# Source rows of x: half of the gathers moved from the second node stage to the W1 stage, through a table in memory

**Profile.** The page is one execution under the profiler, slowest core; times in us unless marked ns, Lnnn a source line. Parts: engine busy times, 40 slices in busy tenths (PEclk is TensorE's granted clock), DMA queues, the critical chain, the costliest instruction groups (busy, mean ns, idle before and its releaser), DMA issues. The chain is left out here.

```text
span 4016.2 us, 38903 instructions
## 1 busy us (share of the span) xinstructions
PE 1053.4 (26%) x3174; PEld 663.8 (17%) x3174; DVE 3194.9 (80%) x13787; ACT 1848.5 (46%) x7050; POOL 2351.0 (59%) x2372
## 2 busy tenths in 40 slices
PE   0010100003312552333300331153443343132321
PEld 0000000001102441111100110143343111122221
DVE  7875755279979998999978997897887687887875
ACT  0001224027760226777730775176666587155553
POOL 7747747767720007777711774277777675267776
PEclk9999555556655655666655665566666555555555
DMA  2214420055510114444303451022222343334332
GB/s 58 62 38 122 135 79 1 8 175 147 146 45 15 57 57 111 121 121 120 110 16 157 140 147 51 26 97 96 95 92 93 121 153 114 31 70 72 74 75 47
DMA packets 131745, 350.67 MB, mean 87 GB/s; under 512 B 49389, under 2 KB 53102, under 8 KB 129848
## 3 DMA queue, kind: packets, MB, share of 16 engines
q0 software_dynamic: 75264, 127.10, 15.5%
q1 hardware_dynamic: 54816, 214.97, 14.8%
q10 hardware_dynamic: 1560, 7.68, 0.5%
HBM read 183.43 MB, written 169.17 MB: 88 GB/s over the span
## 5 line engine op out<-in xcount | busy, mean ns | idle before, releaser
L1189 POOL DMA_INDIRECT big<-sums,s_dstart_i x392 | 375.0, 957 | 261.3 <-POOLq L1112 136.5
L1029 POOL DMA_INDIRECT big<-hidden,src_start_i x196 | 187.4, 956 | 381.3 <-POOLq L1265 321.9
L985 DVE TENSOR_TENSOR_SCAN big<-psum,big 128x99 f32<-128x99 f32 x1300 | 331.5, 339 | 35.4 <-ACT big L959 35.2
L2116 POOL DMA_INDIRECT v_y<-mixed,dst_start_i x196 | 188.0, 959 | 158.7 <-POOLq L937 92.5
L1790 POOL DMA_INDIRECT g_x<-in_x,s_gather x196 | 192.7, 983 | 133.5 <-POOLq L937 71.3
L1809 POOL DMA_INDIRECT out_rows<-g_result,s_scatter x196 | 219.4, 1119 | 77.4 <-issue 55.4
L1154 POOL DMA_INDIRECT back<-record,edge_of x196 | 189.9, 969 | 122.9 <-issue 55.5
L1809 POOL DMA_INDIRECT out_rows<-v_result,d_scatter x196 | 197.7, 1009 | 76.9 <-issue 57.3
L873 POOL DMA_INDIRECT gd_ring<-in_x,dst_gather x196 | 185.6, 947 | 97.4 <-issue 58.5
L1851 POOL DMA_INDIRECT big<-mixed_m,src_start_i x196 | 186.8, 953 | 76.2 <-issue 59.4
L592 POOL DMA_INDIRECT big<-in_x,src_gather x196 | 191.3, 976 | 67.8 <-issue 61.2
(11 more groups left out here) (496 smaller groups left out, 6353.8 us busy)
## 6 DMA issues: line engine op xcount, KB each, us to landing
sums<-big SPq DMA_DIRECT2D x14, 1848.0 KB
zn_x<-in_x SPq DMA_DIRECT2D x38, 625.0 KB
out_rows<-zn_result SPq DMA_DIRECT2D x38, 625.0 KB
zc_x<-in_x SPq DMA_DIRECT2D x36, 625.0 KB
out_rows<-zc_result SPq DMA_DIRECT2D x36, 625.0 KB
hidden<-h_hid SPq DMA_DIRECT2D x28, 462.0 KB, 2.5
x_dst<-gd_ring SPq DMA_DIRECT2D x28, 448.0 KB, 2.6
mixed<-g_y SPq DMA_DIRECT2D x28, 448.0 KB, 2.5
```

The lines of the kernel that those rows point to most:

```text
L985: nc.vector.tensor_tensor_scan(column, goes_on, column, 0.0, ALU.mult, ALU.add).then_inc(summed, 1)
L1029: gp.indirect_dma_start(out=big[:, t, :], out_offset=None, in_=B["hidden"], in_offset=bass.IndirectOffsetOnAxis(ap=B["src_start_i"][:, t:t ...
L1189: gp.indirect_dma_start(out=big[:, t, :], out_offset=None, in_=B["sums"][layer], in_offset=bass.IndirectOffsetOnAxis(ap=B["s_dstart_i"][:, ...
L2116: gp.indirect_dma_start(out=ys[c % 2][:, g, :], out_offset=None, in_=B["mixed"], in_offset=bass.IndirectOffsetOnAxis(ap=B["dst_start_i"][: ...
```

**Starting point.**

| | before |
|---|---|
| time, median of 3 | 4019.71 us (4018.46 to 4022.64) |
| profiled execution: time, span | 4017.89 us, 4016.2 us |
| VectorE (DVE) busy | 3194.9 us, 80% |
| GpSimd (POOL) busy | 2351.0 us, 59% |
| ScalarE (ACT) busy | 1848.5 us, 46% |
| TensorE (PE) busy | 1053.4 us, 26% |
| DMA queue fed by GpSimd (q0) | 75264 packets, 127.10 MB |

**Computes.**

```python
def hconv(x, W, att, b, row, col):
    xw = x @ W
    a_i, a_j = (att[:H], att[H:])
    logits = jax.nn.leaky_relu((xw @ a_i)[row] + (xw @ a_j)[col], NEG_SLOPE)
    alpha = segment_softmax(logits, col, N)
    ...
    edge_feat = B_inv[:, None] * jax.ops.segment_sum(alpha[:, None] * xw[row], col, num_segments=N)
    out = D_inv[:, None] * jax.ops.segment_sum(alpha[:, None] * edge_feat[col], row, num_segments=N)
    return out + b
row, col = (hyperedge_index[0], hyperedge_index[1])
out1 = prelu(hconv(x, W1, att1, b1, row, col), prelu_a)
out1 = hconv(out1, W2, att2, b2, row, col) + x
return prelu(out1, prelu_a)
...
x = _layernorm(x + <the above>, axis=-1)
x = _layernorm(x + <edge network>(x), axis=-1)
```

**Patch.** Half of x's rows in source order, those of the odd chunks, are gathered during the W1 stage into a ring of two buffers and stored in `x_src` in memory. The second node stage gathers the even chunks as before and loads each odd chunk from `x_src` with one plain DMA, issued by GpSimd in the same place of its queue.

```diff
+        x_src = dram("x_src", [EP // 2, D])
...
+class SourceRows:
+    def __init__(self, nc, ctx, B):
+        self.nc, self.B = nc, B
+        self.ring = [ctx.enter_context(nc.sbuf_tensor(f"xs_ring{k}", [P, G, D], F32)) for k in range(2)]
+        self.inn, self.kept = ([semaphore(nc, ctx, f"xs_{n}{k}") for k in range(2)] for n in ("in", "kept"))
+    def gather(self, gp):
+        n = C // 2
+        table = self.B["x_src"].rearrange("(p c g) d -> p c g d", c=n, g=G)
+        def keep(k):
+            gp.wait_ge(self.inn[k % 2], 16 * G * (k // 2 + 1))
+            gp.dma_start(table[:, k, :, :], self.ring[k % 2][:, :, :]).then_inc(self.kept[k % 2], 16)
+        for k in range(n):
+            wait(gp, self.kept[k % 2], 16 * (k // 2))
+            for g in range(G):
+                t = (2 * k + 1) * G + g
+                self.nc.gpsimd.indirect_dma_start(
+                    out=self.ring[k % 2][:, g, :], out_offset=None, in_=self.B["x"],
+                    in_offset=bass.IndirectOffsetOnAxis(ap=self.B["s_gather"][:, t:t + 1], axis=0)).then_inc(self.inn[k % 2], 16)
+            if k >= 1:
+                keep(k - 1)
+        keep(n - 1)
+        for k in range(2):
+            gp.wait_ge(self.kept[k], 16 * (n // 2))
...
 (first_rows)
+        sources = SourceRows(nc, ctx, B)
         block = ctx.enter_context(nc.Block())
+        @block.gpsimd
+        def _(gp):
+            sources.gather(gp)
...
 (second_rows)
-                    for n in range(G):
-                        dve.wait_ge(x_in[n], c * 16)
+                    for arrived in (x_in, [x_loaded])[other]:
+                        dve.wait_ge(arrived, (pair + slot) * 16)
                     vec.tensor_tensor(pre[:, :, :], pre[:, :, :], xs[other][:, :, :], ALU.add).then_inc(added, 1)
...
+            table = B["x_src"].rearrange("(p c g) d -> p c g d", c=C // 2, g=G)
             def gather(c):
                 for g in range(G):
-                    wait(gp, x_in[g], 16 * c)
+                    wait(gp, x_in[g], 16 * (c // 2))
                     t = c * G + g
-                    gp.indirect_dma_start(out=xs[c % 2][:, g, :], out_offset=None, in_=B["x"],
+                    gp.indirect_dma_start(out=xs[0][:, g, :], out_offset=None, in_=B["x"],
...
             for c in range(C + 3):
                 if c < C:
                     wait(gp, added, 2 * c - 2)
-                    gather(c)
+                    if c % 2 == 0:
+                        gather(c)
+                    else:
+                        gp.dma_start(xs[1][:, :, :], table[:, c // 2, :, :]).then_inc(x_loaded, 16)
```

More of the change, by code:

```diff
@@ L1596, in second_rows @@
         y_stored, m_stored = [sem(f"y_stored{k}") for k in range(2)], sem("m_stored")
-        x_in = [sem(f"x_in{n}") for n in range(G)]
+        x_in, x_loaded = [sem(f"x_in{n}") for n in range(G)], sem("x_loaded")
         attr_cleared, attr_in, edge_w_in = sem("attr_cleared"), sem("attr_in"), sem("edge_w_in")
```

**Forecast.** GpSimd was taken to bound the second node stage, with VectorE next. Of 65 us of waits, 14 stay, so 51 are saved, and W1 slowing adds 1: 4019.7 − 51 + 1, about 3970 us, range 3955 to 3992.

**Outcome.** New time over old: 0.984, so faster.

| | before | after |
|---|---|---|
| time, median of 4 | 4020.80 us (4018.46 to 4022.64) | 3956.55 us (3954.39 to 3958.14) |
| ratio | | 0.984, 95% interval 0.9823 to 0.9857 |
| profiled execution: time, span | 4017.89 us, 4016.2 us | 3954.39 us, 3952.7 us |
| VectorE (DVE) busy | 3194.9 us | 3193.8 us |
| GpSimd (POOL) busy | 2351.0 us | 2411.5 us |

The change makes the kernel 64 us faster, 1.6%. VectorE does the same work in less time. GpSimd is busy 60 us longer in all: 127 us of new work stand in the W1 stage, and in the second node stage its busy time falls from 412 to 346 us.

A forecast was written before the change was run, and what follows sets the result against it.

The forecast's parts named there:

- VectorE as the next bound: Second node stage: VectorE needs 32 us for a pair of chunks, becomes the bound, and most of 65.1 us of waits can go.
- GpSimd's time for a pair: Second node stage: 21 indirect transfers, 27 us, and one plain load of 1 to 2 us, about 29 us per chunk pair.
- The W1 stage hides the added work: W1 stage: 98 gathers and 14 stores, about 155 us, fit in GpSimd's idle 233 us; VectorE slows 1 us or less.
- A new wait of 14 us at the release of the result buffer: Second node stage, even chunks: seven gathers ahead of z_free's release cost about 1 us every second chunk, 14 us in all.
- The way to a time that is not faster: Second node stage: GpSimd's queue stalls on odd chunks, even gathers stay late, W1 grows; about 4022 us (0.05 same, 0.02 slower).

**Why the prediction was right.**

**The main cause.** The second node stage was paced by GpSimd's in-order queue: 14 indirect transfers a chunk, 1.06 us each and 0.30 us between two of them once the stage is full, 19.0 us a chunk (18.35 us over all 27 steps, of which the first five are shorter), with VectorE waiting 65 us for gathered rows of x. Half of the gathers taken out left 16.5 us a chunk (16.27 us over all steps), VectorE's own pace, and 56 of the 63.5 us of span were gained there. Three runs show it. With the added work of the W1 stage alone the kernel took 4018.7 us against 4018.6 us for before: the new work by itself costs nothing that can be seen and brings nothing. With 85 us of plain clears put into GpSimd's queue beside the halved gathers it took 4015.2 us: nearly all of the gain was gone, without a transfer more. (The clears also made VectorE busy 28 us longer, but it still waited for GpSimd 41.5 us in all, and GpSimd not for it.) With the other half of the gathers taken out as well it took 3947.8 us, and the pace moved by 0.10 us a chunk only.

**VectorE as the next bound (right).** The prediction gave 32 us for a pair of chunks, VectorE's time before less its waits for gathers; 32.5 us were measured in the mean of all 27 steps, and 32.9 us once the stage is full. VectorE is busy 94 us of 100, and with no gather left in the stage 95 us of 100. The half microsecond over the forecast, some 6 us in the whole stage, is short waits that grew: between the first and the last add of x, the add itself waits 5.2 us for VectorE's own instruction before it (1.3 us before), and a reciprocal 8.1 us for ScalarE (6.0 us).

**GpSimd's time for a pair (mis-sized).** The prediction gave it 29 us: 21 indirect transfers of 1.3 us and a load of 1 to 2 us, 3 us less than VectorE. Once the stage is full, a pair takes GpSimd all of the 32.9 us. Its indirect transfers take 1.16 us each in the mean and 0.30 us between two, 30.7 us; the plain load takes 0.60 us, and behind it stands a wait of 1.67 us for the scatters before it to land. The 1.3 us had seemed borne out by a mean step of 18.3 us before the change, but that mean holds the short first steps; the steady step of 19.0 us gives 1.36 us. VectorE sets the pace all the same: between the first and the last add of x it waited for no row and no release, and without the other gathers the pace moved by 0.10 us a chunk.

**The W1 stage hides the added work (right, its length mis-sized).** The prediction gave 155 us for 98 gathers and 14 stores. They ran from 1262.9 us to the issue of the last store at 1449.6 us, 187 us: one gather took 1.21 us on average where 1.0 us was reckoned, and 33 us were waits for stores to land. That still ends 52 us before the last product add begins, at 1501.9 us. VectorE's 221.9 us did not change, where 1 us of slowing had been allowed.

**A new wait of 14 us at the release of the result buffer (wrong).** The prediction said that in an even chunk seven gathers still stand ahead of that release, and took 14 us off the gain. VectorE waited for it once, 1.8 us, behind the last add of x, where it had waited 4.4 us before the change. The release is an increment that the queue's sequencer gives, and the trace shows it given before the gathers ahead of it have run. In one pair of the changed kernel the seven gathers start on the engine from 2825.17 to 2834.26 us, and the release that stands behind them in the program is given at 2827.2 us:

```profile
L1857 POOLq EVENT_SEMAPHORE  x1: 43/43/43, 2827.2 to 2827.2; - x1
```

That is 2.3 us after the last scatter's issue ended (2824.87), and scatters land in a median of 2.3 us; so the release waits for the scatters' landing and not for the gathers. VectorE needed it at 2833.55 us. Where the queue sets the pace the scatters themselves are late, and the release with them: with the odd chunks' gathers put back, but not waited for, VectorE waited 42.4 us for releases, in 13 waits. The Trainium skill, page "TensorE: Matmul & The Clock Gate", section "Architectural detail: the array is 16× 32×32, not 1× 128×128", states an engine queue 8 deep for GpSimd. The trace agrees, in that five of the seven gathers had not begun on the engine when the sequencer was past all of them.

**What the sum left out.** 4.3 us came at the barrier behind the stage, and 2.5 us in the last chunks, where VectorE waits 1.8 us for releases and not 4.4 us. From the start of the last scatter to VectorE's first copy in the next stage it took 16.7 us before, and 16.8 us both with the second node stage put back and with the odd chunks' gathers put back but not waited for: 196 gathers in the stage each time. It took 12.4 us after the change and 13.0 us with the clears, with 98 gathers, and 11.1 us with none. The time goes with the number of gathers, but no run shows what the engine does in it, and that stays open.

So a net gain of 50 us was forecast (51 less 1), and 64 us were measured: 5 us more of steady pace (56 for 51), about 7 us at the end of the stage, and 1 us that the W1 stage didn't cost. The 5 us are themselves a difference: the new wait of 14 us didn't come, but VectorE's short waits took back 6 us, and 3 of the 65 us had stood before the first add and stayed. All these terms but the short waits moved the time down, so that 3956.6 us stands at the lower edge of the range, 3955. The step that decides, the change of bound from GpSimd to VectorE, was right. That the number fell inside the range was close.

**The way to a time that is not faster.** The prediction named one: GpSimd, in order, could lay up no lead for the even chunks. It nearly was so: with 6.55 us of clears added to a pair, the pair of 32.9 us grew by 4.6 us, so only 2.0 us of more work had room in it.

**What to carry to other kernels.**

Where an engine's queue issues one indirect transfer after another with only the issue gap between them, and another engine waits for what they bring, count the queue's time for its instructions and not the bytes: moving some of them into a stage where that engine is idle gains their time until the next engine's pace is reached, and little beyond. Size the move by that next pace: half of the gathers brought 64 us here, the other half 7 more. And don't charge a semaphore increment on a queue with the engine work ahead of it; see in the trace when the queue gave it.

**What the runs showed of the hardware.**

An indirect transfer's issue on GpSimd is not of fixed length: it took 0.94 to 1.0 us as a rule, and up to 2.3 us beside certain VectorE instructions. The kernel before, a scatter that begins while VectorE's second add of x runs, and then the changed kernel, both engines in order of time:

```profile
2830.17 1.09 DVE L1638 TENSOR_TENSOR g_v<-g_pre,g_x 128x896 f32<-128x896 f32 x1
2830.28 1.84 POOL L1809 DMA_INDIRECT out_rows<-g_result,s_scatter  x1 [0.30 <-issue]
```

```profile
2826.48 0.97 POOL L1827 DMA_INDIRECT g_x<-in_x,s_gather  x1 [0.31 <-issue]
2827.28 1.94 DVE L1287 SCALAR_TENSOR_TENSOR g_full<-s_extra,s_fix,big 128x130 f32<-128x130 f32 x7
...
2827.75 2.27 POOL L1827 DMA_INDIRECT g_x<-in_x,s_gather  x1 [0.30 <-issue]
...
2829.36 1.98 DVE L1692 TENSOR_SCALAR g_result<-g_result,g_u_mean,g_u_inv 128x128 f32<-128x128 f32 x7
2830.33 0.96 POOL L1827 DMA_INDIRECT g_x<-in_x,s_gather  x1 [0.30 <-issue]
```

The scatter ends 0.86 us after the add. The gather that begins beside seven back-to-back VectorE instructions with two SBUF inputs ends 0.8 us after the last of them; its neighbours take 0.97 us.

For the adds of 128x896 with two SBUF inputs (1.09 us each; three in a chunk) the traces give a rule. It is worked out from all six traces of the second node stage. An indirect instruction that began when such an add had run for 50 ns or more, with 0.2 us or more still to run, always took over 1.05 us, and ended 0.81 to 0.86 us after the add: 189 of 189. Where the add began only after the instruction, in its first 0.9 us, and none was running before, none of 237 took over 1.3 us. So what counts is which of the two was first; where the add led by less than 50 ns it went either way. No instruction was stretched beside a scalar-tensor-tensor with a PSUM input (46 met one in the kernel before, 0.9 us after their start), nor beside those with two SBUF inputs of 128 that also sum up (80 met one).

So the same queue costs more or less by how it falls against VectorE. What instructions over 1.3 us took above 1.0 us comes to 38 us in 244 instructions after the change (2620 to 3000 us) and to 21 us in 324 before (2620 to 3060 us). The kernel with the odd chunks' gathers put back, but not waited for, took 27 us more than before, and its scatters and gathers 27.6 us more: there the same sum is 42 us in 321 instructions (2620 to 3080 us), so some 21 of the 27.6 us are such stretches. No run takes VectorE's instructions away to show the cause. The Trainium skill, page "GPSIMD Engine Reference", section "1. Specifications", says that GpSimd shares its SBUF interfaces with VectorE and contends with VectorE instructions in a 2-port perf mode or with two SBUF inputs. The stretches beside the adds agree with that; the summing instructions show none.
